# A graph layer's ring of gathered rows grows from 8 to 32 buffers, with its indices copied 16 at a time

**Trace summary.** One profiled execution on the slowest core, in us unless ns is written; L12 is line 12 of the kernel. 1 busy time (PEld: TensorE's weight loads), 2 busy tenths in 40 slices (PEclk: granted clock), 3 DMA queues, 4 the chain that ended last, 5 costly groups with the idle time before them and its releaser, 6 DMA issues. The chain is left out here.

```text
span 6238.2 us, 67183 instructions
## 1 busy us (share of the span) xinstructions
PE 3084.6 (49%) x12270; PEld 2172.2 (35%) x12271; DVE 1811.0 (29%) x5016; ACT 575.0 (9%) x1637; POOL 3723.9 (60%) x3782
## 2 busy tenths in 40 slices
PE   0795333444444544444444544444444566666664
PEld 0332123333333333333333333333333455555554
DVE  6994123111111411111112211111113343344334
ACT  0000000000000000000000000000001343333333
POOL 0887666666666366666665466666664565556553
PEclk9997655555555655555555655555555777777777
DMA  1001211111111411111112311111113222223223
GB/s 44 1 1 35 62 40 42 43 42 45 42 44 42 119 43 43 44 42 42 43 43 53 110 43 43 44 43 43 44 45 71 79 84 76 80 80 85 79 80 64
DMA packets 238642, 335.08 MB, mean 54 GB/s; under 512 B 76039, under 2 KB 168895, under 8 KB 238492
## 3 DMA queue, kind: packets, MB, share of 16 engines
q0 software_dynamic: 134272, 277.98, 17.4%
q1 hardware_dynamic: 75148, 42.12, 2.2%
q10 hardware_dynamic: 29200, 14.75, 0.8%
HBM read 284.37 MB, written 49.80 MB: 54 GB/s over the span
## 5 line engine op out<-in xcount | busy, mean ns | idle before, releaser
L828 POOL DMA_INDIRECT region<-x_of_type,idx x2496 | 2400.3, 962 | 1540.6 <-issue 881.0
L933 PE MATMUL ps<-oh,region 128*128 128x128 f32 x4992 | 1664.2, 473 | 2208.9 <-issue 1376.4
L933 PEld LDWEIGHTS ps<-oh,region 128*128 128x128 f32 x4992 | 1197.1, 318 | 2676.6 <-issue 2671.5
L828 POOL DMA_INDIRECT region<-attended_rows,idx x856 | 839.3, 980 | 620.3 <-PE ps L973 304.6
L487 DVE COPY idx<-gix 128x4 int32 (+1 forms) x630 | 114.0, 181 | 3131.1 <-PE ps L933 2342.7
L823 POOL DMA_INDIRECT scattered_edges<-region x416 | 481.1, 1156 | 304.5 <-DMA region<-region 177.3
L973 PE MATMUL ps<-region 128*128 128x129 f32 x1712 | 323.8, 347 | 492.0 <-DVE region L649 296.6
L973 PEld LDWEIGHTS ps<-region 128*128 128x128 f32 x1712 | 281.1, 248 | 531.2 <-DVE region L649 316.2
L544 DVE TENSOR_TENSOR oh<-iota_r,rowf 128x512 f32<-128x512 f32 x624 | 431.8, 692 | 96.9 <-issue 88.8
L985 PE MATMUL ps<-region 128*128 128x256 f32 x856 | 343.9, 499 | 36.6 <-ACT region L1055 19.1
L897 PE MATMUL ps<-region 128*128 128x416 f16 x1568 | 318.4, 343 | 33.1 <-DVE region L432 33.1
(11 more groups left out here) (207 smaller groups left out, 1998.0 us busy)
## 6 DMA issues: line engine op xcount, KB each, us to landing
region<-x_of_type,idx POOLq DMA_INDIRECT x2496
x_of_type<-region SPq DMA_DIRECT2D x50, 576.0 KB
x_of_type<-region ACTq DMA_DIRECT2D x25, 576.0 KB
region<-attended_rows,idx POOLq DMA_INDIRECT x856
scattered_edges<-region POOLq DMA_INDIRECT x416
attended_rows<-region SPq DMA_DIRECT2D x5, 650.0 KB, 4.7
bias<-in_L_gnn_biases_dram SPq DMA_DIRECT2D x1, 1728.0 KB
out_dram<-region SPq DMA_DIRECT2D x4, 320.0 KB
```

The source lines that it names most:

```text
L828: pool.indirect_dma_start(out=to[:, slot, :], out_offset=None, in_=source, in_offset=bass.IndirectOffsetOnAxis(ap=idx[:, slot:slot + 1], a ...
L933: pe.matmul(agg[:, bass.ds(bs[u % HALF], P)], grow[:, u, :], oh[:, u, :], start=False, stop=False, skip_group_check=True).then_inc(s_used, 1)
```

**Old kernel.**

- time, median of 3 runs: 6227.38 us (6195.6 to 6462.85)
- profiled execution: 6240.17 us, span 6238.2 us
- GpSimd busy: 3723.9 us (60%)
- TensorE busy: 3084.6 us (49%), weight loads 2172.2 us
- VectorE busy: 1811.0 us (29%)
- ScalarE busy: 575.0 us (9%)
- queue of the gathers and scatters: 134272 packets, 277.98 MB, 17.4% of 16 engines
- first and last gather from `x_of_type` start at: 799.1 and 4729.7 us
- granted TensorE clock, mean: 0.619

**Task.**

```python
for l in range(3):
    X = einsum('ne,ref->rnf', out, weights[l])
    msg = X[edge_type, src] + biases[l][edge_type]
    hidden = segment_sum(msg, dest, num_segments=N)
    out = relu(hidden) if l + 1 < 3 else hidden
x = layernorm(x + out)
# attention: alpha = beta * cos(x[row], x[col]), softmax over the edges of a row,
# sum of alpha * x[col]; then layernorm(x + that)
```

**Change tried.** The graph layers' ring `grow` has GR = 32 buffers in place of U = 8, and `idx` 32 columns in place of 24. The indices are copied 16 at a time: two copies for 32 tiles, the one for slots 16 to 31 after the second one-hot instruction of a turn, the one for the next turn's slots 0 to 15 after the sixth. The loops of GpSimd, TensorE and VectorE have 26 turns over 32 tiles in place of 104 over 8. The one-hots keep 8 buffers and four tiles per instruction, but VectorE no longer waits between two of them for the tiles of the first to be used. `move_tiles` is still done 26 times, once per turn, now over the whole first layer. The semaphore counts are adapted.

```diff
+GR = 32
-        idx = sb("idx", [P, RING], I32)
+        idx = sb("idx", [P, GR], I32)
-        grow = part(U * D).rearrange("p (u d) -> p u d", u=U)
+        grow = part(GR * D).rearrange("p (u d) -> p u d", u=GR)
-        s_g = [sem(f"s_g{u}") for u in range(RING)]
+        s_g = [sem(f"s_g{u}") for u in range(GR)]
-            dve.sem_inc(s_used, U)
+            dve.sem_inc(s_used, GR)
...
-            def put_idx(source, lo, h):
-                nc_.tensor_copy(idx[:, h * HALF:(h + 1) * HALF],
-                                source[:, bass.ds(lo, HALF)]).then_inc(s_idx, 1)
+            def put_idx(source, lo, h, n=HALF):
+                nc_.tensor_copy(idx[:, h * n:(h + 1) * n], source[:, bass.ds(lo, n)]).then_inc(s_idx, 1)
...
-                put_idx(gix, 0, 0)
-                put_idx(gix, HALF, 1)
+                put_idx(gix, 0, 0, GR // 2)
...
-                def match(i, moving):
-                    for h in range(U // HALF):
-                        lo = h * HALF
-                        dve.wait_ge(s_used, i * U + (NT * l + lo + HALF))
-                        nc_.tensor_tensor(oh[:, lo:lo + HALF, :],
+                def match(i):
+                    for g in range(GR // HALF):
+                        lo = g * HALF
+                        dve.wait_ge(s_used, i * GR + (NT * l + lo + HALF + GR - U))
+                        nc_.tensor_tensor(oh[:, lo % U:lo % U + HALF, :],
                                           iota_r[:, :].unsqueeze(1).to_broadcast([P, HALF, P]),
-                                          rowf[:, bass.ds(i * U + lo, HALF)].unsqueeze(2).to_broadcast([P, HALF, P]),
+                                          rowf[:, bass.ds(i * GR + lo, HALF)].unsqueeze(2).to_broadcast([P, HALF, P]),
                                           ALU.is_equal).then_inc(s_oh, HALF)
-
-                        reg_wait(dve, s_used, i * U + (U + NT * l + lo + HALF))
-                        put_idx(gix, i * U + (U + lo), h)
-                    if moving:
+                        if g == 1:
+                            reg_wait(dve, s_used, i * GR + (NT * l + GR))
+                            put_idx(gix, i * GR + GR // 2, 1, GR // 2)
+                        if g == 1 + GR // U:
+                            reg_wait(dve, s_used, i * GR + (NT * l + GR + GR // 2))
+                            put_idx(gix, i * GR + GR, 0, GR // 2)
+
+                with dve.Fori(0, NT // GR) as i:
+                    match(i)
+                    if l == 0:
                         move_tiles(i)
-
-                moves = NB + 1 if l == 0 else 0
-                if moves:
-                    with dve.Fori(0, moves) as i:
-                        match(i, True)
-                with dve.Fori(moves, NT // U) as i:
-                    match(i, False)
...
-                with pool.Fori(0, NT // U) as i:
-                    for u in range(U):
+                with pool.Fori(0, NT // GR) as i:
+                    for u in range(GR):
+                        if u % (GR // 2) == 0:
+                            pool.wait_ge(s_idx, i * 2 + (l * (2 * (NT // GR) + 1) + u // (GR // 2) + 1))
                         if u % HALF == 0:
-
-                            pool.wait_ge(s_idx, i * (U // HALF) + (l * (NT // HALF + 2) + u // HALF + 1))
-                            reg_wait(pool, s_used, i * U + (NT * l + u + HALF))
+                            reg_wait(pool, s_used, i * GR + (NT * l + u + HALF))
                         gather(xt, grow, u)
...
-                with pe.Fori(0, NT // U) as i:
-                    for u in range(U):
+                with pe.Fori(0, NT // GR) as i:
+                    for u in range(GR):
                         if u % HALF == 0:
-                            bs = block_of(pe, blkt, i * (U // HALF) + u // HALF, (NB - 1) * P, HALF)
-                        pe.wait_ge(s_g[u], i * 16 + 16 * (NT // U * l + 1))
-                        pe.wait_ge(s_oh, i * U + (NT * l + u + 1))
-                        pe.matmul(agg[:, bass.ds(bs[u % HALF], P)], grow[:, u, :], oh[:, u, :], start=False,
+                            bs = block_of(pe, blkt, i * (GR // HALF) + u // HALF, (NB - 1) * P, HALF)
+                        pe.wait_ge(s_g[u], i * 16 + 16 * (NT // GR * l + 1))
+                        pe.wait_ge(s_oh, i * GR + (NT * l + u + 1))
+                        pe.matmul(agg[:, bass.ds(bs[u % HALF], P)], grow[:, u, :], oh[:, u % U, :], start=False,
                                   stop=False, skip_group_check=True).then_inc(s_used, 1)
```

More of the change, by code:

```diff
@@ L78, in gnn_program @@
     assert CP <= REST and EP % U == 0 and U == 2 * KR and HW <= 512 and NT <= 1 << DIGIT
+    assert NT % GR == 0 and GR % U == 0 and GR >= RING and NT + GR // 2 <= TW and NB + 1 == NT // GR
     assert R * NP < 1 << ROW_BIT and ROW_BIT + 7 <= 2 * DIGIT
@@ L483, in find_nodes @@
                                               op0=ALU.mult, op1=ALU.add))
-            def put_idx(source, lo, h):
-                nc_.tensor_copy(idx[:, h * HALF:(h + 1) * HALF],
-                                source[:, bass.ds(lo, HALF)]).then_inc(s_idx, 1)
+            def put_idx(source, lo, h, n=HALF):
+                nc_.tensor_copy(idx[:, h * n:(h + 1) * n], source[:, bass.ds(lo, n)]).then_inc(s_idx, 1)
             for l in range(L):
                 if l:
-                    dve.wait_ge(s_used, U + NT * l)
+                    dve.wait_ge(s_used, GR + NT * l)
                 for i in range(XN):
@@ L538, in _ @@
                     find_nodes()
-                def match(i, moving):
-                    for h in range(U // HALF):
-                        lo = h * HALF
-                        dve.wait_ge(s_used, i * U + (NT * l + lo + HALF))
-                        nc_.tensor_tensor(oh[:, lo:lo + HALF, :],
+                def match(i):
[3 more added lines that the diff above has]
+                        nc_.tensor_tensor(oh[:, lo % U:lo % U + HALF, :],
                                           iota_r[:, :].unsqueeze(1).to_broadcast([P, HALF, P]),
-                                          rowf[:, bass.ds(i * U + lo, HALF)].unsqueeze(2).to_broadcast([P, HALF, P]),
+                                          rowf[:, bass.ds(i * GR + lo, HALF)].unsqueeze(2).to_broadcast([P, HALF, P]),
                                           ALU.is_equal).then_inc(s_oh, HALF)
-                        reg_wait(dve, s_used, i * U + (U + NT * l + lo + HALF))
-                        put_idx(gix, i * U + (U + lo), h)
-                    if moving:
-                        move_tiles(i)
-                moves = NB + 1 if l == 0 else 0
-                if moves:
-                    with dve.Fori(0, moves) as i:
-                        match(i, True)
-                with dve.Fori(moves, NT // U) as i:
-                    match(i, False)
-            dve.wait_ge(s_used, U + NT * L)
+                        if g == 1:
[7 more added lines that the diff above has]
+                    if l == 0:
+                        move_tiles(i)
+            dve.wait_ge(s_used, GR + NT * L)
             for i in range(XN):
@@ L846, in _ @@
             for q in range(LEAD):
-                pool.wait_ge(s_idx, L * (NT // HALF + 2) + q + 1)
+                pool.wait_ge(s_idx, L * (2 * (NT // GR) + 1) + q + 1)
                 pool.wait_ge(s_pv, q + 1)
@@ L852, in _ @@
                 for q in range(LEAD, LEAD + SR):
-                    pool.wait_ge(s_idx, i * SR + (L * (NT // HALF + 2) + q + 1))
+                    pool.wait_ge(s_idx, i * SR + (L * (2 * (NT // GR) + 1) + q + 1))
                     reg_wait(pool, s_pv, i * SR + (q + 1))
@@ L948, in attend_step @@
                         slot, turns = (j * HALF + t) % RING, j // SR
-                        landed = 16 * (NT // U * L if slot < U else 0) + 16 * turns + 16
+                        landed = 16 * (NT // GR * L) + 16 * turns + 16
                         pe.wait_ge(s_g[slot], loop * 16 + landed if later else landed)
```

**Effect.** Change in run time: +3.7%.

| | before | after |
|---|---|---|
| time, median of 10 runs | 6221.2 us | 6455.71 us |
| ratio, 95% interval | | 1.0373 [1.0332, 1.0414] |
| span of the profiled execution | 6238.2 us | 6424.1 us |
| gather stage of layers 1, 2, 3: first to last gather | 1269.5, 1268.1, 1253.2 us | 1336.5, 1326.8, 1341.7 us |
| from a layer's last gather to the next one's first | 70.1 and 69.7 us | 72.6 and 80.8 us |

What follows compares the result with a forecast made beforehand. GpSimd was to bound the gather stages at 1.26 to 1.30 us a gather. Its waits, 18% of some 3,800 us, gave up to 690 us, by rate 575; 600 off 6227 made 5630 us, range 5530 to 5850.

Steps and rivals of the forecast that it cites:

- TensorE's halts of 9 to 10 us: In the gather stages, TensorE halts now and then with gathers landed; GpSimd then stands still 4 to 7 us each time.
- a lead of at least 20 us: With 32 buffers and indices 16 at a time, GpSimd leads TensorE by 16 to 32 tiles, longer than a halt.
- the 600 us: Gain in the gather stages from GpSimd's waits ending: up to 690 us by share of time, 575 by rate.
- a stage bound by GpSimd alone: In the gather stages, GpSimd's own pace should set the time, at 1.26 to 1.30 us a gather.
- 1.26 to 1.30 forecast: Time per gather in us expected in the gather stages after the change, against 1.53 in the second layer before.
- The prediction's strongest way to a slower kernel: Longer body slows all TensorE tiles: 1.40 us each plus 10 us per 32, 450 us more, 6680 us; slower: 0.03.
- Its middle case: Only half the tiles go slowly; TensorE bounds the gather stage at about 1.4 us, near 5850 us; no own chance given.
- its own rate of 1.53: Microseconds per gather before the change: GpSimd put out 588 in 900 us inside the second layer.

**Why the prediction was wrong.**

**The main cause.** The kernel got 3.7% slower because GpSimd, which feeds the gather stages, stood still for 874.4 us in the three of them, before for 659.6; the stages took 4005 us and before 3791. A stop now lasts up to 15.6 us where the longest was 7.3 (in 900 us of the second layer), and a copy of 16 indices is what makes it that long: with 32 buffers and the indices copied four at a time the same kernel took 6218.39 us, 0.992 [0.9861, 0.9979] of the kernel before, against 1.0373 [1.0332, 1.0414] with copies of 16. After a stop TensorE needs about 3 us for each group of four tiles, and GpSimd may go on only when all 16 of a copy are used; in one such stop TensorE was back after 3.8 us, and the copy came 5.8 us later.

**The step that failed.** The prediction took TensorE's halts of 9 to 10 us for events of a given length, which a lead of at least 20 us would cover: "more than a halt". Single halts do end while gathers go on, but others follow; what lasts is the crawl that they are part of, and it has no length of its own. Before the change TensorE took up work 1.7 us after GpSimd's last gather in one case and 2.3 us in another (gathers ending at 3010.84 and 2627.13 us, matmuls at 3012.50 and 2629.41 us); the prediction's own rows had one of these pairs, and read it as a halt that happened to end. With 32 buffers GpSimd goes on for 32 gathers, 40 us, and TensorE crawls for most of them: 9 tiles in 32 us, then 24 tiles in 17 us after GpSimd's stop. TensorE's idle time for nothing that the profile shows rose from 335.5 to 539.5 us in 900 us, its longest from 10.8 to 19.6 us. So the buffers bought time that the crawl consumed, and the 600 us that the prediction took off for GpSimd's waits did not come. A second step failed with it: the prediction gave the copies of 16 no cost but a shorter lead, 16 tiles in place of 32, since it expected that the lead would never run out. It ran out some 77 times in the three stages (the gathers come in 80 unbroken runs), and the copies' width is the difference between 0.992 and 1.0373.

**What shows that the gathers do it.** Without the graph layers' gathers no halt of TensorE for nothing that the profile shows is longer than 0.8 us in 300 us of the second layer, and the 2496 register instructions ahead of its products take 37 to 42 ns each; with them some take 1386 ns before and 1399 ns after the change. A pause of about 1.25 us of GpSimd ahead of every four gathers, or of every eight, leaves all of them at 37 to 42 ns. And with a pause of 0.65 us ahead of every four the changed kernel takes 6032.45 us, 0.9644 [0.9551, 0.9737] of the kernel before: GpSimd has 400 us more to do, and the kernel is 3.6% faster than before the change instead of 3.7% slower.

**What was right.** GpSimd does put out a gather every 1.26 us if nothing stops it (a median of 0.95 us and a gap of 0.30). VectorE no longer holds TensorE back between one-hots: 54.7 us of such waits in 900 us, before 104.6. TensorE, out of the crawl, does four tiles in 2.5 to 3 us. What this would have been worth, a stage bound by GpSimd alone, came about only with pauses; with those of 0.65 us GpSimd waited 2.7 us in 900 for TensorE, at some 1.45 us a gather with the pause in it and not the 1.26 to 1.30 forecast.

**The other side.** The prediction's strongest way to a slower kernel was that a body four times as long makes TensorE issue slowly. Its price, 1.71 us a tile, is near the 1.61 us that a gather stage of the changed kernel took for each of its 832 tiles (1336.5 us in the first layer), but its cause was wrong: the kernel before with only the loops made that long took 1.0064 [0.9999, 1.0128] of its time. (Its middle case, 1.4 us a tile, comes by its own rate of 1.53 to 5900 us, and not 5850.) The Trainium skill, on the page Runtime: NRT & Kernel Launch, section Instruction fetch mechanics, says that a taken branch whose target lies outside the pages held stalls the engine while the target is fetched. The runs give that rule no part in these halts: with the pauses of 1.25 us TensorE has the same loops and the same branches, and none of its 2496 register instructions ahead of the products takes over 42 ns.

**What stays open.** Why a run of gathers makes TensorE's sequencer slow isn't settled. The runs tell that it depends on gathers that follow one another without a stop, and that a stop of about 1.25 us prevents it; whether that is a shared path, a queue or the reading of instructions was not tried. The average pace of the gathers does not decide it: before the change one came every 1.52 us (1268.1 us for 832) with the crawl, and with the pause ahead of every eight one every 1.51 us without. That GpSimd fills a tile in the pause need not be what helps, since the crawl also ends when GpSimd only waits; how short a stop may be was not measured between 0.65 us, which leaves some crawl, and 1.25 us. Nor was the kernel before, with its 8 buffers, run with the pauses, so how much of the last gain needs 32 buffers isn't known; the combination of fine copies and pauses wasn't tried either.

**What to carry to other kernels.**

Before a ring is made deeper to cover another engine's halts, look at what ends the halts: if they end time and again right after the feeding engine falls silent, that engine may be their cause, and a deeper ring then prolongs them. A run without its work, or with short pauses in it, tells. A coarser refill saves instructions of an engine that had time to spare (VectorE was 29% busy here) and is paid for at each stop, with the time the consumer needs for the whole batch. An engine's small register instructions, median against longest, tell at a glance whether its sequencer is held up.

**What the runs showed of the hardware.**

- TensorE's sequencer slows while GpSimd issues indirect DMAs without a stop: register instructions of 37 ns take up to 1399 ns, and nine tiles take 32 us where 24 take 17 us. Eight gathers (10 us) and a pause of 1.25 us show none of it, and VectorE's register instructions in the same stage stay at 53 to 57 ns.
- Holding GpSimd back for 0.65 us ahead of every four gathers made the whole kernel 7% faster than the changed kernel without the pauses (0.9644 against 1.0373 of the kernel before).
- Single gathers took 1.3 to 1.4 us in place of 0.95 where they began just after a one-hot instruction of VectorE (1.43 us for one that began at 3012.18 us, the one-hot at 3012.09, with the pauses of 1.25 us ahead of every four; 548 of the 553 gathers over 1.15 us in that trace began within 0.4 us after the start of a one-hot). With the pauses of 1.25 us this happened often enough to lift the mean from 970 to 1048 ns, and it ate part of what the rarer pause had to give.
